# A recurrent mixer in one kernel: early rows normalised on GpSimd, row scales on VectorE alone, and row statistics in another order

## The chip, the core and the metric

One NeuronCore of a Trainium2 chip runs the whole kernel. The metric is the device time of one execution in microseconds. Five engines work from in-order queues of their own and meet only at semaphores: PE (TensorE, matrix products), DVE (VectorE), ACT (ScalarE), POOL (GpSimd) and SP (SyncE, which here only issues DMA transfers).

## What is computed

```python
xn = layernorm(x)                                   # x: 8 x 2048 x 512, over the last axis
d = exp(-exp(time_decay))                           # one rate per column
state[t + 1] = xn[t] + state[t] * d                 # prev[t] = state before row t
v_in, r_in = mix(xn, prev)                          # x * m + prev * (1 - m), with m of v and of r
out = sigmoid(r_in @ Wr.T) * ((v_in @ Wv.T) @ Wo.T)
# second branch: xn and rhs quantised to int8 steps, per row and per column
row = max|xn| / 127;  q = round(xn / row)
g = silu((q @ q_rhs) * row * column_scale)
return x + out * g
```

## The kernel before

The 16384 rows are 128 tiles of 128 rows; a tile is called row t here, since one number per partition belongs to each row. Tiles form groups of four (GT), as a product with the columns across the partitions takes 512 tokens at once: a group's four column chunks are turned, scanned, mixed and split into 16-bit parts, one chunk in each slot. Every engine has a function slot(u, r) and runs it for u = -1 to 127; a loop of 16 slots covers most of them, and a fill written out by hand goes ahead of it, with the preparation of the weights. Nothing but these written orders and the semaphores sets what runs when. In slot u the engines work on different rows, and `live(u, n)` says that row u + n exists:

- DVE: product_back(u) scales the int8 product into f1 (L792); row_sums(u + 12) takes the layer norm's sums (L766); scan(u + 5) runs the recurrence (L736); mix_r_in and mix_v_in (L744, L752); row_moments(u + 12) finishes mean and variance (L771); row_maximum(u + 6) (L776); lower_half_v (L758) after ACT's v_hi; gate_v(u + 1) multiplies the value product with the receptance (L816); row_inverses(u + 6) in odd slots, for two rows (L783).
- ACT: two W operations, chunks times their mix factors (L516, L521), which need the turned rows; sigmoid_f(u) of f1 (L573); integers (L537); normalise(u + 10) writes xn (L542) and needs POOL's row factors; receptance(u + 1) (L577); upper_r and upper_v, the upper parts of the mixes (L526, L532); split_upper (L568), its share of copying xn as 16-bit halves; row_scales(u + 6) in odd slots (L555); scale_rows(u + 4) (L549).
- POOL: the product of sigmoid and f1 (L981), the product with p2 (L985), lower_r (L935), split_lower (L975), the output sum (L996), and in odd slots the row factors of rows u + 11 and u + 12: L950, L957, L964, L966.
- PE: the products R (12 matmuls), VO (12) and F (4) of row u + 1. The first R product of a group waits for each chunk's r_lo of L935.
- SP: turn_halves(u + 9) (a DMA transpose of rows stored before), the load of row u + 15, store_halves(u + 10), turn_rows(u + 4), the store of row u.

From row 8 on a group's rows are turned by DMA: POOL and ACT copy xn as halves, SP stores them and turns them into xT, and the W operation of a group's first chunk, once in four slots, needs all four. Rows 0 to 7 are turned by PE (turn_chunk). In the fill and slot -1 ACT normalises the rows 0 to 9, each behind the row factors of its pair, and rows 8 and 9 are split by ACT and POOL in slot -1 (split_tiles). The scale of a row, max / 127, is written by ACT into lscale; DVE takes its reciprocal into linv, and product_back reads lscale.

Of the kernel before, what the change touches and what calls it, by code (L numbers as in the profile page):

```python
# [42 lines left out]
def mixer_kernel(nc, x, time_decay, mix_k, mix_v, mix_r, Wk, Wv, Wr, Wo, rhs, out):  # L43
# [15 lines left out]
    with ExitStack() as ctx:  # L59
# [6 lines left out]
        def sem(name):  # L66
            return ctx.enter_context(nc.semaphore(name))
# [12 lines left out]
        amax = sb("amax", [P, 2, GT])  # L80
        lscale = sb("lscale", [P, GS, GT])
        linv = sb("linv", [P, GS, GT])
# [88 lines left out]
        wr_ready, wvo_ready, wq_ready = sem("wr_ready"), sem("wvo_ready"), sem("wq_ready")  # L171
        bn_part, stats_done = sem("bn_part"), sem("stats_done")
        rstd_step, rstd_done = sem("rstd_step"), sem("rstd_done")
        xn_done, amax_done, lscale_done, linv_done = sem("xn_done"), sem("amax_done"), sem("lscale_done"), sem("linv_done")
        y_done, q_done = sem("y_done"), sem("q_done")
# [52 lines left out]
        def pairs(u, r, ahead):  # L228

            return (u + ahead) // 2 if isinstance(u, int) else (u - r) // 2 + (r + ahead) // 2  # L230

        def by_dma(u, r, ahead):

            return not (isinstance(u, int) and u + ahead < 2 * GT)
# [29 lines left out]
        def _(sp):  # L264
# [11 lines left out]
            def store_halves(t):  # L276
                g = t // GT
                sp.wait_ge(act_split, t - 2 * GT + 1)
                sp.wait_ge(pool_split, t - 2 * GT + 1)
                if g >= 4:  # L280
                    sp.wait_ge(xT_turned[g % 2], 64 * ((g - 2) // 2))
                sp.dma_start(split_rows[t % (2 * GT), :, :].rearrange("(p h) f -> p h f", h=2),
                             halves[:, t % (2 * GT), :, :, :].rearrange("p h k f -> p h (k f)")).then_inc(split_stored[t % GT], 16)
# [57 lines left out]
        def _(pe):  # L341
# [14 lines left out]
            def turn_chunk(u, r):  # L356
                c = (r + 6) % GT
                g = ((r + 6) // GT) % 2
                wait(pe, xn_done, u + 6 - c + GT)
                wait(pe, scan_done, u + 5)  # L360
                for j in range(GT):
                    last = pe.transpose(XT_ps[r % 2][:, j * P:(j + 1) * P], xn[:, g * GT + j, c * P:(c + 1) * P], ident[:, :])
                last.then_inc(xT_done, 1)
# [112 lines left out]
        def _(act):  # L476
# [73 lines left out]

            def row_scales(u, r):
                ja, ga, gs = (r + 6) % GT, ((r + 6) // GT) % 2, ((r + 6) // GT) % GS
                if ja % 2 == 1:
                    wait(act, amax_done, u + 7)
                    act.activation(lscale[:, gs, ja - 1:ja + 1], amax[:, ga, ja - 1:ja + 1], ACT.Copy,  # L555
                                   scale=1.0 / INT8_MAX).then_inc(lscale_done, 1)

            def rhs_magnitudes():
# [5 lines left out]
            def split_upper(u, r):  # L564
                first = 1 if r % 2 == 1 else 2
                wait(act, xn_done, u + 11)
                wait(act, split_stored[(r + 10) % GT], groups(u, r, 10) * 16 - 32)
                act.copy(row_halves(r, first, HC), row_bits(r, first, HC)).then_inc(act_split, 1)  # L568
# [10 lines left out]
            def slot(u, r):  # L579
# [7 lines left out]
                if live(u, 2):  # L587
                    integers(u, r)
                if live(u, 10):
                    normalise(u, r)  # L590
                if live(u, 1):
                    receptance(u, r)
                if live(u, 5):
                    upper_r(u, r)
                    upper_v(u, r)
                for v, q in split_tiles(u, r):
                    split_upper(v, q)
                if live(u, 6):
                    row_scales(u, r)
                if live(u, 4):  # L600
                    scale_rows(u, r)

            def fill():
# [5 lines left out]
                normalise(*of(3, 10))  # L609
                row_scales(*of(1, 6))  # L610
                act.wait_ge(mix_ready, 1)
# [9 lines left out]
                copy_wo(3)  # L621
                normalise(*of(4, 10))
                rhs_magnitudes()
# [5 lines left out]
                scale_rows(*of(0, 4))  # L629
                normalise(*of(5, 10))  # L630
                upper_wvo(0)
# [4 lines left out]
                mix_x_v(*of(2, 5))  # L636
                row_scales(*of(3, 6))
# [3 lines left out]
                normalise(*of(6, 10))  # L641
                upper_wr(3)
# [3 lines left out]
                integers(*of(0, 2))  # L646
                normalise(*of(7, 10))
                upper_wvo(2)
# [7 lines left out]
                normalise(*of(8, 10))  # L656

# [5 lines left out]
        def _(dve):  # L663
# [109 lines left out]
            def row_maximum(u, r):  # L773
                ja, ga = (r + 6) % GT, ((r + 6) // GT) % 2
                wait(dve, xn_done, u + 7)
# [3 lines left out]
            def row_inverses(u, r):  # L779
                ja, gs = (r + 6) % GT, ((r + 6) // GT) % GS  # L780
                if ja % 2 == 1:
                    wait(dve, lscale_done, pairs(u, r, 6) + 1)
                    dve.reciprocal(linv[:, gs, ja - 1:ja + 1], lscale[:, gs, ja - 1:ja + 1]).then_inc(linv_done, 1)  # L783

            def product_back(u, r):
                wait(dve, F_done, u + 1)
                if isinstance(u, int) and u == 0:
                    dve.wait_ge(rscale_ready, 1)
                if ending(u):
                    dve.wait_ge(out_done, u - 1)  # L790
                F_bank = XT_ps[0] if ending(u) else F_ps
                dve.scalar_tensor_tensor(out=f1[:, r % 2, :], in0=F_bank[:, :], scalar=lscale[:, (r // GT) % GS, r % GT:r % GT + 1],  # L792
                                         in1=rscale[:, :], op0=ALU.mult, op1=ALU.mult).then_inc(f1_done, 1)
# [24 lines left out]

            def slot(u, r):
                if live(u, 0) and not ending(u):  # L820
                    product_back(u, r)
                if closing(u):
                    product_back(u + 1, r + 1)
                if live(u, 12):
                    row_sums(u, r)
                if live(u, 5):
                    scan(u, r)
                if live(u, 12):
                    wait(dve, bn_part, u + 13)
# [12 lines left out]
                if live(u, 5):  # L842
                    lower_half_v(u, r)
                if live(u, 1) and not closing(u):
                    gate_v(u, r)
                if live(u, 6):
                    row_inverses(u, r)
                if ending(u):
                    last_output(u, r)

            def fill():
# [36 lines left out]
                lower_wr(0)  # L888
                row_inverses(*of(1, 6))
                fold_maxima(1)  # L890
                lower_wr(1)
# [12 lines left out]
                scan(*of(3, 5))  # L904
                row_inverses(*of(3, 6))
                mix_r_in(*of(3, 5))
                row_sums(*of(9, 12))
# [15 lines left out]
        def _(pool):  # L923
# [49 lines left out]
            def split_lower(u, r):  # L973
                first = 1 if r % 2 == 1 else 2
                pool.tensor_copy(row_halves(r, 0, first), row_bits(r, 0, first)).then_inc(pool_split, 1)  # L975

            def slot(u, r):

                if live(u, 0) and not ending(u):
                    wait(pool, sf_done, u + 1)  # L980
                    pool.tensor_tensor(sf[:, r % 2, :], sf[:, r % 2, :], f1[:, r % 2, :], ALU.mult).then_inc(silu_done, 1)  # L981
                if live(u, 0) and not ending(u):
# [5 lines left out]
                if live(u, 12) and (r + 12) % 2 == 1:  # L988
                    row_variances(u, r)
                for v, q in split_tiles(u, r):  # L990
                    split_lower(v, q)
                if live(u, 12) and (r + 12) % 2 == 1:
                    row_roots(u, r)
                if live(u, 0) and not ending(u):
                    wait(pool, prod_done, u + 1)
                    pool.tensor_tensor(x_sb[:, r % RING, :], x_sb[:, r % RING, :], sf[:, r % 2, :], ALU.add).then_inc(out_done, 1)  # L996
                if live(u, 12) and (r + 12) % 2 == 1:
# [46 lines left out]
```

## Time and profile before

| | |
|---|---|
| median of 3 runs | 834.27 us (833.5 to 835.04) |
| profiled execution, its own time | 833.85 us |
| its span, first to last instruction | 831.8 us |
| granted TensorE clock, mean of the span | 0.998 |
| busy: PE, DVE, ACT, POOL | 808.6 (97%), 779.2 (94%), 779.0 (94%), 760.6 (91%) us |

The time outside the span is 2.05 us. A busy share is time in which an instruction of the engine was under way; instructions overlap their neighbours a little, so the start of the next one can lie before the end of the last. In the timelines each row begins with its start in the span and its duration; an idle stretch before it and what ended that stand in brackets.

### The profile page before, as it was taken

What the parts mean: (1) busy time and instruction counts of PE and PEld (TensorE: products, weight loads), DVE (VectorE), ACT (ScalarE), POOL (GpSimd) and SP (SyncE); (2) the same over time, 40 slices, a digit from 0 to 9 for tenths busy, and PEclk for the clock granted to TensorE, in tenths of its full rate; (3) what the DMA queues carried; (4) which work ended last, traced back from release to release, by engine and by line L of the source; (5) the groups of instructions that cost most, each with busy time, mean ns of one, the idle gap of its engine ahead of it and who ended that gap; (6) DMA issues with size and microseconds to landing.
All of it is one profiled execution on the core that took longest, in us unless ns stands there. A gap on an engine that the chain in (4) does not pass through costs nothing.

```text
span 831.8 us, 14504 instructions
## 1 busy us (share of the span) xinstructions
PE 808.6 (97%) x3709; PEld 366.2 (44%) x3709; DVE 779.2 (94%) x1258; ACT 779.0 (94%) x1360; POOL 760.6 (91%) x900
## 2 busy tenths in 40 slices
PE   3999999999999999999999999999999999999998
PEld 3544444444444444444444444444444444444444
DVE  7989999999999999999999999999999999999973
ACT  6989999999999999999999999999999999999862
POOL 2669999999999999999999999999999999999885
PEclk9999999999999999999999999999999999999999
DMA  9247877877777777767777777777777777776421
GB/s 323 70 116 187 177 198 191 188 194 194 196 189 194 196 189 195 197 184 198 200 194 190 189 202 186 199 197 192 191 191 201 188 196 194 188 191 159 127 72 56
DMA packets 252802, 151.34 MB, mean 182 GB/s; under 512 B 202460, under 2 KB 202728, under 8 KB 252776
## 3 DMA queue, kind: packets, MB, share of 16 engines
q1 hardware_dynamic: 252752, 151.05, 68.5%
q8 instruction: 8, 0.13, 0.1%
q14 instruction: 18, 0.15, 0.1%
q10 hardware_dynamic: 24, 0.01, 0.0%
HBM read 37.75 MB, written 65.01 MB: 124 GB/s over the span
## 4 chain that ended last, share of the span: by engine, by line
POOL 54%; DMA 15%; issue 14%; PE 10%; ACT 5%; SPq 1%; DVE 1%; POOLq 1%; ACTq 0%; DVEq 0%
POOL gate L981 14%; POOL gate L985 12%; POOL r_lo L935 11%; DMA xT<-split_rows 8%; DMA split_rows<-halves 6%; POOL x_sb L996 6%; POOL halves L975 4%; POOL rstd L957 4%; ACT gate L573 1%; PE R_ps L427 1%; PE R_ps L429 1%; PE R_ps L428 1%; PE VO_ps L429 1%; PE F_ps L441 1%; PE VO_ps L428 1%
## 5 line engine op out<-in xcount | busy, mean ns | idle before, releaser
L427 PE MATMUL R_ps<-wr_hi,r_hi 128*128 128x512 f16 x512 | 194.0, 379 | 5.4 <-ACT gate L577 2.4
L429 PE MATMUL R_ps<-wr_hi,r_lo 128*128 128x512 f16 x512 | 194.0, 379 | 0.0
L428 PE MATMUL R_ps<-wr_lo,r_hi 128*128 128x512 f16 x512 | 194.0, 379 | 0.0
L427 PE MATMUL VO_ps<-wvo_hi,v_hi 128*128 128x512 f16 x512 | 193.6, 378 | 0.3 <-DVE gate L816 0.2
L428 PE MATMUL VO_ps<-wvo_lo,v_hi 128*128 128x512 f16 x512 | 193.6, 378 | 0.0
L429 PE MATMUL VO_ps<-wvo_hi,v_lo 128*128 128x512 f16 x512 | 193.6, 378 | 0.0
L985 POOL TENSOR_TENSOR gate<-gate 128x512 f32<-128x512 f32 x127 | 162.0, 1276 | 18.2
L981 POOL TENSOR_TENSOR gate<-gate 128x512 f32<-128x512 f32 x127 | 161.9, 1275 | 16.9 <-ACT gate L573 15.9
L996 POOL TENSOR_TENSOR x_sb<-x_sb,gate 128x512 f32<-128x512 f32 x127 | 162.0, 1275 | 0.3
L736 DVE TENSOR_TENSOR_SCAN state<-XT,state,xT 128x512 f32<-128x512 f32 x120 | 153.4, 1279 | 6.1 <-ACT W L521 5.6
L935 POOL TENSOR_TENSOR r_lo<-r,r_hi 128x512 f16<-128x512 f32 x128 | 148.7, 1161 | 9.8 <-ACT r_hi L526 9.8
L441 PE MATMUL F_ps<-wq,qT 128*128 128x512 bf16 x508 | 130.4, 379 | 0.0
L542 ACT ACTIVATE xn<-x_sb,nmr,rstd 128x512 f32<-128x512 f32 x128 | 104.2, 816 | 10.9 <-POOL nmr L966 5.8
L816 DVE SCALAR_TENSOR_TENSOR gate<-VO_ps,wback,gate 128x512 f32<-128x512 f32 x127 | 94.3, 743 | 13.7 <-PE VO_ps L429 13.7
L744 DVE SCALAR_TENSOR_TENSOR r<-state,bmix,W 128x512 f32<-128x512 f32 x128 | 95.7, 748 | 11.6 <-DVE state L736 1.3
L792 DVE SCALAR_TENSOR_TENSOR gate<-F_ps,lscale,rscale 128x512 f32<-128x512 f32 x127 | 93.6, 737 | 0.2
L758 DVE TENSOR_TENSOR v_lo<-Y_ps,v_hi 128x512 f16<-128x512 f32 x124 | 85.8, 692 | 7.8 <-ACT v_hi L532 2.4
L752 DVE SCALAR_TENSOR_TENSOR Y_ps<-state,bmix,W 128x512 f32<-128x512 f32 x124 | 92.9, 750 | 0.0
L549 ACT ACTIVATE y<-xn,linv 128x512 int16<-128x512 f32 x128 | 91.9, 718 | 0.0
L766 DVE BATCH_NORM_STATS2 bn<-x_sb 128x6 f32<-128x512 f32 x128 | 87.5, 683 | 3.9 <-DMA x_sb<-in_L_attn_x_dram 3.8
L573 ACT ACTIVATE gate<-gate 128x512 f32<-128x512 f32 x128 | 79.1, 618 | 12.8 <-DVE gate L792 12.7
L516 ACT ACTIVATE W<-xT,amix 128x512 f32<-128x512 f32 x120 | 82.0, 683 | 8.4 <-DMA xT<-split_rows 7.4
(130 smaller groups left out, 1241.3 us busy)
## 6 DMA issues: line engine op xcount, KB each, us to landing
x_sb<-in_L_attn_x_dram SPq DMA_DIRECT2D x128, 256.0 KB, 2.8
out_dram<-x_sb SPq DMA_DIRECT2D x127, 256.0 KB, 2.5
split_rows<-halves SPq DMA_DIRECT2D x120, 256.0 KB, 2.2
yT<-y SPq DMA_TRANSPOSE x128, 2.4
xT<-split_rows SPq DMA_TRANSPOSE x120, 3.3
gate<-in_L_attn_Wo_dram SPq DMA_DIRECT2D x1, 1024.0 KB, 8.1
state<-in_L_attn_Wv_dram SPq DMA_DIRECT2D x1, 1024.0 KB, 10.6
gate<-in_L_attn_Wr_dram SPq DMA_DIRECT2D x1, 1024.0 KB, 12.7
```

The costliest lines, as they stand in the source:

```text
L427: pe.matmul(bank[:, out], hi[:, g, c, cols], w_hi[:, c, out], start=(c == 0), stop=False)
L428: pe.matmul(bank[:, out], hi[:, g, c, cols], w_lo[:, c, out], start=False, stop=False)
L429: last = pe.matmul(bank[:, out], lo[:, g, c, cols], w_hi[:, c, out], start=False, stop=(c == HC - 1))
L441: last = pe.matmul(bank[:, :], qT[:, (r + 1) % GT, c * P:(c + 1) * P], wq[:, c, :], start=(c == 0), stop=(c == HC - 1))
L542: act.activation(xn[:, g * GT + j, 0:H], x_sb[:, ring, :], ACT.Identity, bias=nmr[:, g, j:j + 1], scale=rstd[:, g, j:j + 1]).then_inc(xn_d ...
L736: dve.tensor_tensor_scan(state[:, c, k + 1:k + GTOK + 1], rate[:, c:c + 1].to_broadcast([P, GTOK]), turned(u, r), state[:, c, k:k + 1], AL ...
L744: dve.scalar_tensor_tensor(out=r32[:, p, :], in0=state[:, c, k:k + GTOK], scalar=bmix[:, 1, c:c + 1], in1=tr_ps[:, :], op0=ALU.mult, op1=A ...
L816: dve.scalar_tensor_tensor(out=p2[:, (r + 1) % 2, :], in0=VO_ps[:, :], scalar=wback[:, 0:1], in1=sr[:, (r + 1) % 2, :], op0=ALU.mult, op1= ...
L935: pool.tensor_tensor(r_lo[:, g, c, :], r32[:, p, :], r_hi[:, g, c, :], ALU.subtract).then_inc(r_lo_done, 1)
L981: pool.tensor_tensor(sf[:, r % 2, :], sf[:, r % 2, :], f1[:, r % 2, :], ALU.mult).then_inc(silu_done, 1)
L985: pool.tensor_tensor(sf[:, r % 2, :], sf[:, r % 2, :], p2[:, r % 2, :], ALU.mult).then_inc(prod_done, 1)
L996: pool.tensor_tensor(x_sb[:, r % RING, :], x_sb[:, r % RING, :], sf[:, r % 2, :], ALU.add).then_inc(out_done, 1)
```

## The change

POOL normalises rows 4 to 9: four in the fill, behind their row factors, rows 8 and 9 in slot -1, where it also copies all of their halves by itself; then follow lower_r and the factors of rows 10 and 11. ACT loses these normalises and its share of the copies of rows 8 and 9. PE and SP wait for other semaphores accordingly. ACT's row_scales is gone: DVE takes the reciprocal of the maximum and multiplies it by 127 (row_steps), product_back reads the maximum, and the 1/127 goes into rscale once. In DVE's slot row_sums stands ahead of product_back, row_moments directly behind scan, and row_inverses ahead of gate_v with row_steps behind it. The row factors of a pair keep their places in POOL's slots. The diff, cut to its core (lines in round brackets sum up):

```diff
@@ names and semaphores @@
-        lscale = sb("lscale", [P, GS, GT])
+        arec = sb("arec", [P, GS, GT])
...
+        def pooled(t):
+            return isinstance(t, int) and GT <= t < 10
@@ SP: store_halves @@
-                sp.wait_ge(act_split, t - 2 * GT + 1)
+                if not pooled(t):
+                    sp.wait_ge(act_split, t - 9)
@@ PE: turn_chunk @@
-                wait(pe, xn_done, u + 6 - c + GT)
+                pe.wait_ge(xn_pooled if g == 1 else xn_done, GT)
@@ ACT @@
-            def row_scales(u, r):
-                ja, ga, gs = (r + 6) % GT, ((r + 6) // GT) % 2, ((r + 6) // GT) % GS
-                if ja % 2 == 1:
-                    wait(act, amax_done, u + 7)
-                    act.activation(lscale[:, gs, ja - 1:ja + 1], amax[:, ga, ja - 1:ja + 1], ACT.Copy,
-                                   scale=1.0 / INT8_MAX).then_inc(lscale_done, 1)
...
-                if live(u, 10):
+                own = live(u, 10) and not pooled(u + 10)
+                if own:
                     normalise(u, r)
...
-                for v, q in split_tiles(u, r):
-                    split_upper(v, q)
-                if live(u, 6):
-                    row_scales(u, r)
+                if own:
+                    split_upper(u, r)
...
(fill: normalise(*of(4, 10)) to normalise(*of(8, 10)) and both row_scales go)
-                act.copy(rscale[:, :], F_ps[:, :]).then_inc(rscale_ready, 1)
+                act.activation(rscale[:, :], F_ps[:, :], ACT.Copy, scale=1.0 / INT8_MAX).then_inc(rscale_ready, 1)
@@ DVE @@
             def row_inverses(u, r):
...
-                    wait(dve, lscale_done, pairs(u, r, 6) + 1)
-                    dve.reciprocal(linv[...], lscale[...]).then_inc(linv_done, 1)
+                    wait(dve, amax_done, u + 7)
+                    dve.reciprocal(arec[...], amax[...]).then_inc(arec_done, 1)
+
+            def row_steps(u, r):
+                ja, gs = (r + 6) % GT, ((r + 6) // GT) % GS
+                if ja % 2 == 1:
+                    wait(dve, arec_done, pairs(u, r, 6) + 1)
+                    dve.scalar_tensor_tensor(out=linv[:, gs, ja - 1:ja + 1], in0=arec[:, gs, ja - 1:ja + 1], scalar=INT8_MAX,
+                                             in1=arec[:, gs, ja - 1:ja + 1], op0=ALU.mult, op1=ALU.max).then_inc(linv_done, 1)
...
(product_back: scalar=amax[:, (r // GT) % 2, ...] in place of lscale[:, (r // GT) % GS, ...])
             def slot(u, r):
+                if live(u, 12):
+                    row_sums(u, r)
                 if live(u, 0) and not ending(u):
                     product_back(u, r)
                 if closing(u):
                     product_back(u + 1, r + 1)
                 if live(u, 12):
-                    row_sums(u, r)
+                    wait(dve, bn_part, u + 13)
                 if live(u, 5):
                     scan(u, r)
                 if live(u, 12):
-                    wait(dve, bn_part, u + 13)
+                    row_moments(u, r)
                 if live(u, 5):
                     mix_r_in(u, r)
                     mix_v_in(u, r)
-                if live(u, 12):
-                    row_moments(u, r)
...
+                if live(u, 6):
+                    row_inverses(u, r)
                 if live(u, 1) and not closing(u):
                     gate_v(u, r)
                 if live(u, 6):
-                    row_inverses(u, r)
+                    row_steps(u, r)
...
(fill: a row_steps behind each of the two row_inverses)
@@ POOL @@
             def slot(u, r):
+                if isinstance(u, int) and u == -1:
+                    first_rows()
+                    lower_r(u, r)
+                    row_factors(*of(11, 12))
+                    return
...
+            def normalise(t):
+                j, g = t % GT, (t // GT) % 2
+                pool.wait_ge(rstd_done, t // 2 + 1)
+                pool.tensor_scalar(xn[:, t % (2 * GT), 0:H], x_sb[:, t, :], rstd[:, g, j:j + 1], nmr[:, g, j:j + 1],
+                                   ALU.mult, ALU.add).then_inc(xn_pooled, 1)
+
+            def first_rows():
+                for t in range(2 * GT, 10):
+                    normalise(t)
+                    pool.wait_ge(xn_pooled, t + 1 - GT)
+                    pool.tensor_copy(row_halves(t - 10, 0, HC), row_bits(t - 10, 0, HC)).then_inc(pool_split, 1)
...
                 row_factors(*of(5, 12))
+                normalise(4)
+                normalise(5)
                 row_factors(*of(7, 12))
+                normalise(6)
+                normalise(7)
                 lower_r(*of(0, 5))
```

## Rows read from the trace of the kernel before

**Rows 1.** The page's chain that ended last, shares by engine.
```profile
POOL 54%; DMA 15%; issue 14%; PE 10%; ACT 5%; SPq 1%; DVE 1%; POOLq 1%; ACTq 0%; DVEq 0%
```

**Rows 2.** Timeline of PE, slots 56 and 57, the F products: start, us, instruction.
```profile
400.91 1.03 PE L441 MATMUL F_ps<-wq,qT 128*128 128x512 bf16 x4
...
406.95 1.03 PE L441 MATMUL F_ps<-wq,qT 128*128 128x512 bf16 x4
```

**Rows 3.** Timeline of POOL, L981 of slots 1, 7 and 113.
```profile
60.31 1.27 POOL L981 TENSOR_TENSOR gate<-gate 128x512 f32<-128x512 f32 x1
...
99.36 1.28 POOL L981 TENSOR_TENSOR gate<-gate 128x512 f32<-128x512 f32 x1 [1.35 <-ACT gate L573]
...
747.02 1.29 POOL L981 TENSOR_TENSOR gate<-gate 128x512 f32<-128x512 f32 x1
```

**Rows 4.** Timeline of POOL, slots 56 to 59.
```profile
399.81 1.28 POOL L981 TENSOR_TENSOR gate<-gate 128x512 f32<-128x512 f32 x1
...
405.37 1.27 POOL L981 TENSOR_TENSOR gate<-gate 128x512 f32<-128x512 f32 x1
...
409.27 0.39 POOL L975 COPY halves<-xn 128x256 int16<-128x256 int16 x1
...
411.80 0.20 POOL L966 TENSOR_TENSOR nmr<-mrs,minus_one 128x2 f32<-128x2 f32 x1
411.95 1.28 POOL L981 TENSOR_TENSOR gate<-gate 128x512 f32<-128x512 f32 x1
...
414.60 1.16 POOL L935 TENSOR_TENSOR r_lo<-r,r_hi 128x512 f16<-128x512 f32 x1
415.70 0.61 POOL L975 COPY halves<-xn 128x512 int16<-128x512 int16 x1
...
417.69 1.27 POOL L981 TENSOR_TENSOR gate<-gate 128x512 f32<-128x512 f32 x1
```

**Rows 5.** Timeline of ACT, slots 58 and 59.
```profile
412.03 0.82 ACT L542 ACTIVATE xn<-x_sb,nmr,rstd 128x512 f32<-128x512 f32 x1
...
413.83 0.58 ACT L532 CAST v_hi<-Y_ps 128x512 f16<-128x512 f32 x1
...
415.75 0.69 ACT L516 ACTIVATE W<-xT,amix 128x512 f32<-128x512 f32 x1 [0.20 <-DMA xT<-split_rows]
...
416.99 0.61 ACT L573 ACTIVATE gate<-gate 128x512 f32<-128x512 f32 x1
```

**Rows 6.** Waits, 150 to 750 us: total us, times, longest.
```profile
ACT xn L542 <- POOL nmr L966: 1.4, 9, 0.2
```

**Rows 7.** Timeline of DVE, end of slot 57 and slots 58, 59.
```profile
409.52 0.15 DVE L783 RECIPROCAL linv<-lscale 128x2 f32<-128x2 f32 x1
409.59 0.73 DVE L792 SCALAR_TENSOR_TENSOR gate<-F_ps,lscale,rscale 128x512 f32<-128x512 f32 x1
...
414.44 0.69 DVE L758 TENSOR_TENSOR v_lo<-Y_ps,v_hi 128x512 f16<-128x512 f32 x1
415.05 0.74 DVE L816 SCALAR_TENSOR_TENSOR gate<-VO_ps,wback,gate 128x512 f32<-128x512 f32 x1
415.71 0.74 DVE L792 SCALAR_TENSOR_TENSOR gate<-F_ps,lscale,rscale 128x512 f32<-128x512 f32 x1
416.37 0.68 DVE L766 BATCH_NORM_STATS2 bn<-x_sb 128x6 f32<-128x512 f32 x1
```

**Rows 8.** Timeline of POOL, ACT and DVE around slot -1.
```profile
43.96 0.20 POOL L950 TENSOR_TENSOR vpe<-mv,eps 128x2 f32<-128x2 f32 x1
...
45.28 0.20 POOL L966 TENSOR_TENSOR nmr<-mrs,minus_one 128x2 f32<-128x2 f32 x1
45.51 0.81 ACT L542 ACTIVATE xn<-x_sb,nmr,rstd 128x512 f32<-128x512 f32 x1 [3.23 <-POOL nmr L966]
...
47.48 1.28 DVE L736 TENSOR_TENSOR_SCAN state<-decay,state,XT 128x512 f32<-128x512 f32 x1 [2.43 <-ACT W L521]
...
52.36 0.75 DVE L792 SCALAR_TENSOR_TENSOR gate<-F_ps,lscale,rscale 128x512 f32<-128x512 f32 x1
```

More of the change, by code:

```diff
@@ L171, in mixer_kernel @@
         wr_ready, wvo_ready, wq_ready = sem("wr_ready"), sem("wvo_ready"), sem("wq_ready")
-        bn_part, stats_done = sem("bn_part"), sem("stats_done")
+        bn_part, stats_done, xn_pooled = sem("bn_part"), sem("stats_done"), sem("xn_pooled")
         rstd_step, rstd_done = sem("rstd_step"), sem("rstd_done")
-        xn_done, amax_done, lscale_done, linv_done = sem("xn_done"), sem("amax_done"), sem("lscale_done"), sem("linv_done")
+        xn_done, amax_done, arec_done, linv_done = sem("xn_done"), sem("amax_done"), sem("arec_done"), sem("linv_done")
         y_done, q_done = sem("y_done"), sem("q_done")
@@ L565, in split_upper @@
                 first = 1 if r % 2 == 1 else 2
-                wait(act, xn_done, u + 11)
+                wait(act, xn_done, u + 5)
                 wait(act, split_stored[(r + 10) % GT], groups(u, r, 10) * 16 - 32)
@@ L609, in fill @@
                 normalise(*of(3, 10))
-                row_scales(*of(1, 6))
                 act.wait_ge(mix_ready, 1)
@@ L621, in fill @@
                 copy_wo(3)
-                normalise(*of(4, 10))
                 rhs_magnitudes()
@@ L629, in fill @@
                 scale_rows(*of(0, 4))
-                normalise(*of(5, 10))
                 upper_wvo(0)
@@ L636, in fill @@
                 mix_x_v(*of(2, 5))
-                row_scales(*of(3, 6))
                 act.wait_ge(inverse_spread, 1)
@@ L640, in fill @@
                 upper_wvo(1)
-                normalise(*of(6, 10))
                 upper_wr(3)
@@ L646, in fill @@
                 integers(*of(0, 2))
-                normalise(*of(7, 10))
                 upper_wvo(2)
@@ L653, in fill @@
                 act.wait_ge(scale_spread, 1)
-                act.copy(rscale[:, :], F_ps[:, :]).then_inc(rscale_ready, 1)
+                act.activation(rscale[:, :], F_ps[:, :], ACT.Copy, scale=1.0 / INT8_MAX).then_inc(rscale_ready, 1)
                 upper_wvo(3)
-                normalise(*of(8, 10))
             fill()
@@ L774, in row_maximum @@
                 ja, ga = (r + 6) % GT, ((r + 6) // GT) % 2
-                wait(dve, xn_done, u + 7)
+                if pooled(u + 6):
+                    dve.wait_ge(xn_pooled, u + 7 - GT)
+                elif filling(u):
+                    dve.wait_ge(xn_done, u + 7)
+                else:
+                    wait(dve, xn_done, u + 1)
                 dve.tensor_reduce(amax[:, ga, ja:ja + 1], xn[:, ga * GT + ja, :], AX_X, ALU.max,
@@ L779, in row_inverses @@
             def row_inverses(u, r):
+                ja, ga, gs = (r + 6) % GT, ((r + 6) // GT) % 2, ((r + 6) // GT) % GS
+                if ja % 2 == 1:
+                    wait(dve, amax_done, u + 7)
+                    dve.reciprocal(arec[:, gs, ja - 1:ja + 1], amax[:, ga, ja - 1:ja + 1]).then_inc(arec_done, 1)
+            def row_steps(u, r):
                 ja, gs = (r + 6) % GT, ((r + 6) // GT) % GS
                 if ja % 2 == 1:
-                    wait(dve, lscale_done, pairs(u, r, 6) + 1)
-                    dve.reciprocal(linv[:, gs, ja - 1:ja + 1], lscale[:, gs, ja - 1:ja + 1]).then_inc(linv_done, 1)
+                    wait(dve, arec_done, pairs(u, r, 6) + 1)
+                    dve.scalar_tensor_tensor(out=linv[:, gs, ja - 1:ja + 1], in0=arec[:, gs, ja - 1:ja + 1], scalar=INT8_MAX,
+                                             in1=arec[:, gs, ja - 1:ja + 1], op0=ALU.mult, op1=ALU.max).then_inc(linv_done, 1)
             def product_back(u, r):
@@ L791, in product_back @@
                 F_bank = XT_ps[0] if ending(u) else F_ps
-                dve.scalar_tensor_tensor(out=f1[:, r % 2, :], in0=F_bank[:, :], scalar=lscale[:, (r // GT) % GS, r % GT:r % GT + 1],
+                dve.scalar_tensor_tensor(out=f1[:, r % 2, :], in0=F_bank[:, :], scalar=amax[:, (r // GT) % 2, r % GT:r % GT + 1],
                                          in1=rscale[:, :], op0=ALU.mult, op1=ALU.mult).then_inc(f1_done, 1)
@@ L889, in fill @@
                 row_inverses(*of(1, 6))
+                row_steps(*of(1, 6))
                 fold_maxima(1)
@@ L905, in fill @@
                 row_inverses(*of(3, 6))
+                row_steps(*of(3, 6))
                 mix_r_in(*of(3, 5))
@@ L975, in split_lower, with add_rows @@
                 pool.tensor_copy(row_halves(r, 0, first), row_bits(r, 0, first)).then_inc(pool_split, 1)
+            def add_rows(u, r):
+                wait(pool, prod_done, u + 1)
+                pool.tensor_tensor(x_sb[:, r % RING, :], x_sb[:, r % RING, :], sf[:, r % 2, :], ALU.add).then_inc(out_done, 1)
             def slot(u, r):
+                if isinstance(u, int) and u == -1:
[3 more added lines that the diff above has]
+                    return
+                factors = live(u, 12) and (r + 12) % 2 == 1
                 if live(u, 0) and not ending(u):
@@ L981, in slot @@
                     pool.tensor_tensor(sf[:, r % 2, :], sf[:, r % 2, :], f1[:, r % 2, :], ALU.mult).then_inc(silu_done, 1)
-                if live(u, 0) and not ending(u):
                     wait(pool, p2_done, u + 1)
@@ L987, in slot @@
                     lower_r(u, r)
-                if live(u, 12) and (r + 12) % 2 == 1:
+                if factors:
                     row_variances(u, r)
-                for v, q in split_tiles(u, r):
-                    split_lower(v, q)
-                if live(u, 12) and (r + 12) % 2 == 1:
+                if live(u, 10):
+                    split_lower(u, r)
+                if factors:
                     row_roots(u, r)
                 if live(u, 0) and not ending(u):
-                    wait(pool, prod_done, u + 1)
-                    pool.tensor_tensor(x_sb[:, r % RING, :], x_sb[:, r % RING, :], sf[:, r % 2, :], ALU.add).then_inc(out_done, 1)
-                if live(u, 12) and (r + 12) % 2 == 1:
+                    add_rows(u, r)
+                if factors:
                     row_shifts(u, r)
+            def normalise(t):
[8 more added lines that the diff above has]
+                    pool.tensor_copy(row_halves(t - 10, 0, HC), row_bits(t - 10, 0, HC)).then_inc(pool_split, 1)
             def fill():
```

## The prediction

> **What bounds the kernel now.** I first read the chain that ended last [rows 1]: more than half of the span lies on POOL, and 15% on transfers. Then I asked what PE itself needs. Its F product begins at 400.91 and again at 406.95 [rows 2], so 28 matmuls back to back take 6.04 us. POOL's first multiplication (L981) begins at 60.31 in slot 1 and at 747.02 in slot 113 [rows 3]: 112 slots in 686.71 us, 6.13 each, 12.263 for a pair. PE is therefore 0.09 a slot faster than what sets the pace, and its 97% is a share that hides this.
>
> POOL's timeline of slots 56 to 59 [rows 4] is next. From L981 to L981 an even slot takes 405.37 - 399.81 = 5.56, an odd one, which has the row factors of a pair in it, 411.95 - 405.37 = 6.58. That makes 12.14 a pair without an idle moment. The other 0.12 is the wait at every fourth slot for the DMA transpose of the split rows: ACT's L516 at 415.75 starts late by 0.20 [rows 5], and POOL's L981 of slot 59 then begins at 417.69 and not at 405.37 + 12.14 = 417.51.
>
> So three engines run in a ring with 1% to spare, and the question for every edit is which link of the ring it lengthens. One link is visible already: in 9 places ACT's normalise waits for POOL's last row factor [rows 6]; row 412.03 starts 0.03 after L966 ends at 411.80 + 0.20 [rows 4, 5].
>
> **The change in the slots.** (a) ACT loses row_scales: one operation in each odd slot, about 0.1. It lies behind split_upper; in even slots, which turn out to decide, it isn't there. Worth nothing by itself.
>
> (b) DVE gains row_steps in odd slots. The trace has no such operation; the reciprocal of the same shape holds DVE for 409.59 - 409.52 = 0.07 [rows 7]. Nothing and 0.2 (a wait between dependent small operations) are the ends; gate_v lies between the two, so I take 0.07. In the odd slot DVE is not the last link, as shown below.
>
> (c) row_moments goes between scan and mix_r_in. mix_r_in has to wait for the end of the scan, so this hides some 0.09 of DVE in each slot. It shortens DVE's sum, but DVE then waits at lower_half_v for ACT's v_hi, as it does in even slots now (414.44 is 0.03 after L532's end at 413.83 + 0.58 [rows 5, 7]). Gain: none at this link.
>
> (d) row_sums goes ahead of product_back. This is the costly one. f1 feeds ACT's sigmoid, and the sigmoid feeds POOL's L981. Before, DVE went from gate_v straight to f1; after, the 0.68 us of L766 stand between, which hold DVE for 0.60 (as L758 with 0.69 holds it for 415.05 - 414.44 = 0.61). scan starts no earlier or later for it, since both stood ahead of it anyhow.
>
> Now follow the ring with this in it, from L981 of slot 57 at 405.37. POOL ends L966 at 412.00, 6.63 later [rows 4]. ACT's normalise of slot 58 needs that factor: 412.03. The ACT instructions behind it in order are normalise, receptance, upper_r and upper_v, and upper_v begins at 413.83 (1.80) and ends at 414.41 [rows 5]. DVE: lower_half_v 414.44, gate_v 415.05, free at 415.71 [rows 7]. Today f1 starts there and is done at 416.45, so ACT, which reaches the sigmoid only at 416.99, never waits for it. After the change row_sums starts at 415.71, f1 at 416.31, done at 417.05; the sigmoid starts at 417.08, takes 0.61 (row 416.99), ends 417.69, and POOL starts 0.09 after a sigmoid's end (416.99 + 0.61 to 417.69 [rows 4, 5]): 417.78. L981 to L981 is then 12.41 for the pair, and the chain closes on itself: slot 59 is odd again. It has no slack in it, every link is an engine in order or a wait in the code, and it is longer than POOL's own 12.14. POOL will stand idle 0.27 before each odd slot's L981.
>
> A second ring without POOL is nearly as long: f1 0.74, +0.03, sigmoid, integers, normalise, receptance, upper_r, upper_v, then DVE's lower_half_v, gate_v, row_sums, f1. From the sigmoid's start to the normalise's are two operations of about 0.52 each; so 0.77 + 1.03 + 1.80 + 0.58 + 0.03 + 0.61 + 0.66 + 0.60 = 6.08 in an even slot, 0.14 more in an odd one with both small operations: 12.30. It doesn't decide by itself but leaves little room for unevenness.
>
> Sum over the slots 1 to 113: 56 pairs of 12.41 are 694.96 instead of 686.71, +8.25; the pair to slot 115, the last with row_sums, +0.26. The late transfers are the unknown in it. Of the present 686.71, 56 x 12.14 = 679.84 is POOL's own, 6.9 is lateness. The first three pairs, 60.31 to 99.36 [rows 3], have 39.05 - 36.42 = 2.63 of it, in two groups, so about 1.05 each above the new 12.41: 2.1. The other 4.3 in 26 groups are 0.16 each, below 0.27, and vanish behind the new ring but for a few: 0.5. Ends: 0, if the wider slots also cure the early ones, and 6.9, if transfers stay late behind the new ring. I take 2.6.
>
> PE hides none of that: it overtakes to the point where the first R product of a group needs the last r_lo (L935), which moves with POOL. From about slot 115 on PE runs at its 6.04 to the end, so the whole shift at that place arrives at the end.
>
> **The change in the fill.** ACT stood idle 3.23 us before normalise of row 8 at 45.51, for the factor that POOL finished at 45.48 [rows 8]. With that row on POOL, ACT goes on to the W operations (before: after this normalise) as soon as its weights are done, and DVE's scan, which idled 2.43 before 47.48, can start at about 45.15 (DVE free at 45.05, plus about 0.1 for the added row_steps; DVE has the work of this part back to back). f1 of slot 0 was 52.36 - 47.48 = 4.88 behind that scan; now 0.60 + 0.07 more, less nothing: 50.7. f1 of slot 1 by the second ring 6.08 later, 56.8, and L981 of slot 1 another 0.74 + 0.03 + 0.61 + 0.09 = 1.47: 58.2 in place of 60.31, a gain of 2.1. The five other normalises that leave ACT's fill lie beside PE's weight products and buy nothing of their own.
>
> POOL must keep up with that. The price of a POOL normalise isn't in the trace. Near it are the int16 copy with one input (0.61 for 512 elements, 0.39 for 256) and the two-input product, 1.28 [rows 4]. I take 0.65, since the normalise has one tensor input; ends 0.6 and 1.3. The copy of 1024 elements is 0.39 + 3 x 0.22 = 1.05. The two rows of slot -1 then take 2 x (0.65 + 0.1 + 1.05) = 3.6 from 45.48: 49.1. Behind them queue lower_r (1.10, 414.60 to 415.70) and the factors of rows 10 and 11 (43.96 to 45.48, 1.52): 51.7. ACT's normalise of slot 0 waits for these, and L981 of slot 1 comes 5.78 after them: 57.5, before 58.2. With 1.3 a row it is 58.8 instead, and the gain 1.5. SP's queue: the stores of rows 8 and 9 wait at 49.1 and not at 52; turn_rows behind them is not needed before slot 1. The four rows in POOL's earlier fill fall into its idle stretches. The Trainium skill ("GPSIMD Engine Reference", "Elementwise — side-by-side cycle accounting") gives 1.03 cycles per element for light one-input bodies and 2.6 for two inputs; by it the normalise would be near the copy, and the step of 0.22 for 256 elements [rows 4] is that rate; the two-input price would cost the sum 0.6.
>
> **Sum.** 8.25 + 0.26 + 2.6 - 2.1 = +9.0 on the profiled execution's 833.85 (span 831.8 and 2.05 around it): 842.9. The median shown is 0.42 above that execution: 843.3.
>
> **Rivals.** (1) The lateness of f1 is absorbed, and the fill's 2.1 is all: 832.2. It needs the ring from L966 to L981 to be 0.27 shorter than its rows, or the normalises not to wait for POOL. For it: only 9 waits of 0.16 on average are listed in the 600 us of that view [rows 6], so at most places ACT may have slack there. Against it: DVE and ACT alone still make 12.30, above 12.14. Faster side, decides if a pair stays below 12.30 or so. 0.08. (2) Both rings and the transfers are late in turn, and a pair costs 12.6: 56 x 0.19 = 10.6 more, 851 with the late transfers behind it. For: all four engines have under 0.1 a slot to spare. Against: no engine's own work grows by it. 0.08. (3) The ring is as said, but the fill gives nothing, as POOL's rows 8 and 9 hold up lower_r and the factors by more than worked out: 845.4. 0.06. (4) Gain and loss cancel within the measure: 0.03. The forecast: 0.75.
>
> **Numbers.** Likeliest 843.3. Low end: no late transfers at all (-2.6) and a fill gain 1 us larger: 839.7. High end: all lateness stays (+4.3) and 1.5 for unevenness: 849.1. Rivals 1, 2 and 4 lie outside. 0.2% is 1.7 us, about what a measurement tells from no change. Faster 0.08, same 0.03, slower 0.89.
>
> **What would show it.** L981 of odd slots 12.4 apart, with POOL idle some 0.3 before them and waiting for ACT's sigmoid; ACT's L573 waiting for f1 in odd slots, which it doesn't do now; L981 of slot 1 near 58.2; ACT's first W operation of slot -1 near 42, ahead of the 45.51 at which its idle stretch ends now [rows 8]. If pairs are 12.2 or less, step (d) is wrong; if POOL's idle time is there but ACT waits for transfers, the late transfers were mis-sized.

## The result, and the profile after

The changed kernel takes 841.29 us (median of 4 runs, 841.1 to 841.88), beside 833.88 for the kernel before in the same comparison (4 runs): a ratio of 1.0091, 95% interval 1.0073 to 1.0108. It is slower, by 7.4 us. The profiled execution took 841.1 us with a span of 839.3, 7.5 more than before.

The page's chain that ended last no longer runs through POOL [rows 1] but to and fro between ACT and DVE:

```profile
ACT 32%; DVE 28%; issue 23%; PE 8%; POOL 3%; DMA 3%; ACTq 1%; DVEq 1%; SPq 1%; POOLq 0%
```

POOL's first multiplication, now L996, in slots 1 and 113 (start, us, instruction, and in brackets the idle time before it):

```profile
58.03 1.28 POOL L996 TENSOR_TENSOR gate<-gate 128x512 f32<-128x512 f32 x1 [0.49 <-ACT gate L571]
...
753.97 1.27 POOL L996 TENSOR_TENSOR gate<-gate 128x512 f32<-128x512 f32 x1 [0.24 <-ACT gate L571]
```

Slot 1 starts 2.28 us earlier than before [rows 3]. Of these, 0.57 are not the change's: DVE's first reciprocal for the mix factors (L675, L685 before) stands ahead of everything that was changed and begins at 8.62 here and at 9.19 before. Each profile is one execution, and such starts differ. From slot 1 on 56 pairs take 695.94 us, 12.427 each, where they took 686.71: 9.23 more. In slot 113 the kernel is 6.95 behind, in slot 115 7.20; DVE's last output ends 6.91 behind, and the last stores land another 0.6 later.

Inside the slots, POOL's timeline of slots 57 to 59, then ACT's and DVE's, to be read against [rows 4, 5, 7]:

```profile
406.14 1.27 POOL L996 TENSOR_TENSOR gate<-gate 128x512 f32<-128x512 f32 x1 [0.24 <-ACT gate L571]
...
412.56 0.20 POOL L972 TENSOR_TENSOR nmr<-mrs,minus_one 128x2 f32<-128x2 f32 x1
412.71 1.28 POOL L996 TENSOR_TENSOR gate<-gate 128x512 f32<-128x512 f32 x1
...
418.55 1.27 POOL L996 TENSOR_TENSOR gate<-gate 128x512 f32<-128x512 f32 x1 [0.24 <-ACT gate L571]
```

```profile
412.27 0.60 ACT L542 CAST qT<-yT 128x512 bf16<-128x512 int16 x1
412.79 0.82 ACT L547 ACTIVATE xn<-x_sb,nmr,rstd 128x512 f32<-128x512 f32 x1
...
414.59 0.58 ACT L537 CAST v_hi<-Y_ps 128x512 f16<-128x512 f32 x1
...
417.84 0.63 ACT L571 ACTIVATE gate<-gate 128x512 f32<-128x512 f32 x1 [0.27 <-DVE gate L794]
```

```profile
410.21 0.24 DVE L784 SCALAR_TENSOR_TENSOR linv<-arec 128x2 f32<-128x2 f32 x1
410.37 0.68 DVE L756 BATCH_NORM_STATS2 bn<-x_sb 128x6 f32<-128x512 f32 x1
410.97 0.73 DVE L794 SCALAR_TENSOR_TENSOR gate<-F_ps,amax,rscale 128x512 f32<-128x512 f32 x1
...
415.20 0.69 DVE L748 TENSOR_TENSOR v_lo<-Y_ps,v_hi 128x512 f16<-128x512 f32 x1 [0.27 <-ACT v_hi L537]
...
416.47 0.68 DVE L756 BATCH_NORM_STATS2 bn<-x_sb 128x6 f32<-128x512 f32 x1
417.07 0.73 DVE L794 SCALAR_TENSOR_TENSOR gate<-F_ps,amax,rscale 128x512 f32<-128x512 f32 x1
```

L996 to L996 is 12.41. Follow it: the row factor ends at 412.76, normalise begins at 412.79, upper_v 1.80 later, DVE's L748 at 415.20, row_sums 416.47, f1 417.07, the sigmoid 417.84, POOL 418.55, having idled 0.24. But normalise at 412.79 also begins just when ACT is through with L542 (412.27 and some 0.52): the ring through POOL and the one of ACT and DVE alone end at the same moment. The waits of 150 to 750 us (us in total, times, longest) show the second one in every slot:

```profile
ACT gate L571 <- DVE gate L794: 31.0, 93, 0.4
...
DVE v_lo L748 <- ACT v_hi L537: 24.9, 94, 0.3
POOL gate L996 <- ACT gate L571: 12.6, 48, 0.3
...
ACT W L521 <- DMA xT<-split_rows: 0.5, 2, 0.3
```

ACT waits for f1 93 times, and for transfers only twice. In the fill (timelines of ACT, DVE and POOL), the W operation of slot -1 begins at 41.68, the scan at 44.60 and not 47.48, f1 of slot 0 at 50.48 and not 52.36 [rows 8]; a POOL normalise takes 0.77, a copy of 1024 elements 1.04:

```profile
41.68 0.66 ACT L521 ACTIVATE W<-XT,amix 128x512 f32<-128x512 f32 x1
...
44.60 1.28 DVE L726 TENSOR_TENSOR_SCAN state<-decay,state,XT 128x512 f32<-128x512 f32 x1
...
45.09 0.77 POOL L1016 TENSOR_SCALAR xn<-x_sb,rstd,nmr 128x512 f32<-128x512 f32 x1
45.92 1.04 POOL L1024 COPY halves<-xn 128x1024 int16<-128x1024 int16 x1
...
50.48 0.73 DVE L794 SCALAR_TENSOR_TENSOR gate<-F_ps,amax,rscale 128x512 f32<-128x512 f32 x1
```

### The profile page after: what moved, and what is told of

Its sections match the earlier page's. It is cut to its first block, busy times and chain, and to the rows that moved or that the text cites. A ratio compares the mean times of both kernels' runs of the same rounds, so it can differ in the third digit from the quotient of the medians.

```text
span 839.3 us, 14483 instructions
## 1 busy us (share of the span) xinstructions
PE 806.3 (96%) x3645; PEld 363.1 (43%) x3709; DVE 782.6 (93%) x1322; ACT 760.4 (91%) x1288; POOL 767.4 (91%) x906
## 4 chain that ended last, share of the span: by engine, by line
ACT 32%; DVE 28%; issue 23%; PE 8%; POOL 3%; DMA 3%; ACTq 1%; DVEq 1%; SPq 1%; POOLq 0%
DVE gate L794 8%; DVE bn L756 8%; ACT gate L575 8%; ACT v_hi L537 7%; ACT qT L542 7%; ACT xn L547 5%; DVE gate L818 5%; ACT r_hi L531 3%; DVE linv L784 2%; DMA xT<-split_rows 2%; PE R_ps L432 1%; PE R_ps L434 1%; PE R_ps L433 1%; PE VO_ps L433 1%; PE VO_ps L434 1%
## 5 line engine op out<-in xcount | busy, mean ns | idle before, releaser
L996 POOL TENSOR_TENSOR gate<-gate 128x512 f32<-128x512 f32 x127 | 161.8, 1274 | 25.6 <-ACT gate L571 25.6
L446 PE MATMUL F_ps<-wq,qT 128*128 128x512 bf16 x444 | 116.6, 379 | 3.4
L748 DVE TENSOR_TENSOR v_lo<-Y_ps,v_hi 128x512 f16<-128x512 f32 x124 | 85.7, 691 | 31.5 <-ACT v_hi L537 30.8
L547 ACT ACTIVATE xn<-x_sb,nmr,rstd 128x512 f32<-128x512 f32 x122 | 99.0, 813 | 1.0 <-POOL nmr L972 1.0
L794 DVE SCALAR_TENSOR_TENSOR gate<-F_ps,amax,rscale 128x512 f32<-128x512 f32 x127 | 92.9, 732 | 0.2
L432 PEld LDWEIGHTS R_ps<-wr_hi,r_hi 128*128 128x128 f16 x512 | 49.8, 97 | 96.3 <-issue 36.3
```

The costliest lines, as they stand in the source:

```text
L432: pe.matmul(bank[:, out], hi[:, g, c, cols], w_hi[:, c, out], start=(c == 0), stop=False)
L547: act.activation(xn[:, g * GT + j, 0:H], x_sb[:, ring, :], ACT.Identity, bias=nmr[:, g, j:j + 1], scale=rstd[:, g, j:j + 1]).then_inc(xn_d ...
```

## The experiments

Three questions: is the place of row_sums the cause, which of the two rings holds 12.41, and what is the fill worth? The kernels before and after and the twelve of the experiments in one table: median us, ratio to the kernel before on the same chip with its interval, and from the profile the start of POOL's first multiplication in slots 1 and 113 and the mean pair between them.

| kernel | median | ratio | slot 1 | slot 113 | pair |
|---|---|---|---|---|---|
| before | 834.27 | | 60.31 | 747.02 | 12.26 |
| after | 841.29 | 1.0091 (1.0073 to 1.0108) | 58.03 | 753.97 | 12.43 |
| f1_first | 831.42 | 0.9972 (0.9955 to 0.9988) | 58.20 | 744.51 | 12.26 |
| sums_first_only | 843.58 | 1.0125 (1.0091 to 1.0159) | 60.04 | 756.47 | 12.44 |
| shifts_early | 846.42 | 1.0152 (1.0122 to 1.0182) | 59.54 | 759.19 | 12.49 |
| steps_hidden | 885.32 | 1.0613 (1.0584 to 1.0643) | 58.68 | 797.07 | 13.19 |
| fill_only | 832.67 | 0.9978 (0.9965 to 0.9991) | 56.78 | 742.89 | 12.25 |
| hidden_one | 885.36 | 1.0609 (1.0585 to 1.0634) | 58.89 | 797.79 | 13.19 |
| hidden_one_shifts | 885.38 | 1.061 (1.0586 to 1.0634) | 59.58 | 797.54 | 13.18 |
| f1_first_one | 831.94 | 0.9976 (0.9959 to 0.9993) | 58.45 | 746.11 | 12.28 |
| hidden_psum | 842.44 | 1.0135 (1.012 to 1.0151) | 58.59 | 754.83 | 12.43 |
| hidden_psum_shifts | 848.06 | 1.0205 (1.0189 to 1.022) | 59.78 | 760.78 | 12.52 |
| f1_hidden_psum | 837.57 | 1.0073 (1.0059 to 1.0086) | 58.00 | 750.34 | 12.36 |
| order_back | 829.08 | 0.9979 (0.9961 to 0.9997) | 58.12 | 742.22 | 12.22 |

The kernel before was 834.7 on the chip of the first four, 834.35 on that of the next four, 831.2 on that of the last four; so the ratios are to be compared, not the medians. They don't settle all either: 1.0135 of hidden_psum beside 1.0091 of the changed kernel can lie in the chip, as the changed kernel itself was not run on that one.

**f1_first** undoes the one swap:

```diff
 def slot(u, r):                      # DVE, changed kernel
-    row_sums; product_back; wait bn_part; scan; row_moments
+    product_back; row_sums; wait bn_part; scan; row_moments
```

> The changed kernel with one thing undone: in DVE's slot product_back stands ahead of row_sums again; the moments stay behind the scan. Theory A (row_sums between gate_v and f1 lengthens the ring through ACT's sigmoid): a pair of slots falls from 12.41 to POOL's own 12.14 plus late transfers, some 12.2 to 12.26, and with L981 of slot 1 at 57 to 58 us the kernel takes 829 to 832 us, faster than the kernel before by the gain of the fill. Rival B (the loss comes from what else was added in the slots, the second small operation or the moved moments): pairs stay at 12.4 and the time near 841. The wait for row_sums now stands directly behind it and ahead of the scan, which may hold DVE 0.1 a slot.

831.42: all of the loss is gone and the fill's gain is left. Theory A.

**sums_first_only** puts row_sums ahead of product_back in the kernel before and changes nothing else.

> The kernel before with one thing done: row_sums ahead of product_back in DVE's slot. Theory A: pairs of 12.4 in place of 12.26 and no gain in the fill, so 842 to 845 us. Rival B: the time of the kernel before, 834, or less.

843.58, theory A again. 55 of its 57 pairs to slot 115 are 12.41 to 12.51. Here DVE has one small operation in odd slots instead of two, so its own ring with ACT is shorter, and its waits for f1 come 48 times, once a pair, where the changed kernel has 93:

```profile
ACT gate L573 <- DVE gate L792: 14.2, 48, 0.4
```

In the other slot of each pair ACT waits for POOL's row factor instead: normalise comes 0.1 to 0.2 later behind L537 than in the slots without a factor, and begins 0.02 to 0.04 after the factor's end, in all 48 pairs. POOL's and ACT's timelines:

```profile
414.92 0.20 POOL L966 TENSOR_TENSOR nmr<-mrs,minus_one 128x2 f32<-128x2 f32 x1
415.15 0.81 ACT L542 ACTIVATE xn<-x_sb,nmr,rstd 128x512 f32<-128x512 f32 x1
```

So the ring through POOL's row factor makes 12.41 by itself, as worked out.

**shifts_early**: in POOL's odd slots

```diff
-    add_rows(u, r); row_shifts(u, r)
+    row_shifts(u, r); add_rows(u, r)
```

> The changed kernel, with POOL's row_shifts ahead of the output sum in odd slots, so that ACT's normalise gets its factor 1.2 us earlier. If the ring through POOL's row factor alone sets the 12.41, pairs fall to about 12.25 and the time to 832 or 833. If the ring of DVE and ACT alone (f1, sigmoid to upper_v, lower_half_v to row_sums) is as long, pairs stay at 12.4 and the time at 841, and ACT's normalise no longer begins together with the end of the factor.

The factor is early now: normalise begins 1.13 or more after its end. DVE's f1 of three slots in succession still comes at 402.62, 408.70, 415.01:

```profile
402.62 0.73 DVE L794 SCALAR_TENSOR_TENSOR gate<-F_ps,amax,rscale 128x512 f32<-128x512 f32 x1
...
408.70 0.73 DVE L794 SCALAR_TENSOR_TENSOR gate<-F_ps,amax,rscale 128x512 f32<-128x512 f32 x1
...
415.01 0.73 DVE L794 SCALAR_TENSOR_TENSOR gate<-F_ps,amax,rscale 128x512 f32<-128x512 f32 x1
```

12.39: the second ring alone has that length too. What neither theory had is the further 5 us. In the profile it is 5.22 at slot 113, and 1.52 of that is there before anything that the edit touches (L675 begins at 10.14 and not at 8.62), so no cause in the edit is shown for it. The other 3.7 arise in the slots. The output sum comes later, SP's store of the output waits for it, and turn_halves is queued behind that store; the waits of the two kernels, SP's queue first of the changed kernel, then of this one, then ACT's of this one:

```profile
SPq L336 <- POOL x_sb L985: 8.9, 48, 0.2
```

```profile
SPq L336 <- POOL x_sb L985: 34.2, 48, 0.7
```

```profile
ACT W L521 <- DMA xT<-split_rows: 10.3, 24, 0.6
```

**steps_hidden**: in DVE's slot

```diff
     row_maximum(u, r)
+    row_inverses(u, r); row_steps(u, r)
...
-    row_inverses(u, r); gate_v(u, r); row_steps(u, r)
+    gate_v(u, r)
```

> The changed kernel, with both small operations on the row maxima between row_maximum and lower_half_v, where DVE waits 0.25 us for v_hi anyhow. The ring of DVE and ACT alone becomes some 0.2 shorter a pair, 12.2. If that ring alone sets the pace the time falls to about 831. If the ring through POOL's row factor is as long by itself, pairs stay at 12.4 and the time at 841, with ACT's normalise waiting for POOL's factor in even slots.

885 is 44 us above the higher of the two answers and 54 above the lower. The small operation on 128x2 elements takes 1.10 us, and it ends when POOL's r_lo does (405.48 and 405.47); DVE's and POOL's timelines:

```profile
404.38 1.10 DVE L784 SCALAR_TENSOR_TENSOR linv<-arec 128x2 f32<-128x2 f32 x1
```

```profile
404.31 1.16 POOL L939 TENSOR_TENSOR r_lo<-r,r_hi 128x512 f16<-128x512 f32 x1
```

**hidden_one** has `tensor_scalar(linv, arec, INT8_MAX, None, ALU.mult)` in place of the operation with two inputs; **hidden_one_shifts** has shifts_early's swap as well.

> As steps_hidden, but row_steps multiplies by 127 with one tensor input (a tensor_scalar without the maximum, which never decides since 1/max is positive), in place of an operation with two inputs from SBUF. If the 1.10 us of that small operation in steps_hidden come from its two SBUF inputs while POOL is busy, it now takes 0.15 to 0.2 and hides in the wait for v_hi; the ring of DVE and ACT falls to about 12.2, the ring through POOL's factor holds 12.41, and the time is 841. If the place itself is the trouble (a wait for the maximum), it stays near 885.

> Both rings shortened with row_sums still ahead of f1: the one-input steps hidden ahead of lower_half_v, and POOL's row_shifts ahead of the output sum. If the two rings are all that holds 12.4, pairs fall to 12.2 to 12.3 and the time to 831 to 837, the upper end where the transfers come late as in shifts_early. If a third ring stands at the same length, 841 or more.

One input doesn't help: 1.11 us, to 406.46, with POOL's r_lo ending at 406.43. Hidden_one_shifts tells nothing of the rings, as this wait drowns them.

```profile
405.35 1.11 DVE L784 TENSOR_SCALAR linv<-arec 128x2 f32<-128x2 f32 x1
```

```profile
405.27 1.16 POOL L939 TENSOR_TENSOR r_lo<-r,r_hi 128x512 f16<-128x512 f32 x1
```

**hidden_psum** writes the reciprocals to a free corner of PSUM, at the same place of the order, from slot 3 on. Against hidden_one:

```diff
-    dve.reciprocal(arec[...], amax[...])
-    dve.tensor_scalar(linv[...], arec[...], INT8_MAX, None, ALU.mult)
+    dve.reciprocal(XT_ps[1][:, at:at + 2], amax[...])
+    dve.tensor_scalar(linv[...], XT_ps[1][:, at:at + 2], INT8_MAX, None, ALU.mult)
```

> As hidden_one, with the reciprocals of the maxima kept in PSUM, so that the small multiplication reads nothing from SBUF; it stands at the same place, beside POOL's r_lo. If its 1.11 us come from a port of SBUF that it shares with POOL, it takes 0.2 now, the ring of DVE and ACT falls to about 12.2, the ring through POOL's factor still holds 12.41, and the time is 841. If it has to do with the place or with the write of linv, it stays at 885.

```profile
409.91 0.16 DVE L790 TENSOR_SCALAR linv<-XT 128x2 f32<-128x2 f32 x1
```

```profile
409.83 1.16 POOL L945 TENSOR_TENSOR r_lo<-r,r_hi 128x512 f16<-128x512 f32 x1
...
413.61 0.19 POOL L976 TENSOR_TENSOR nmr<-mrs,minus_one 128x2 f32<-128x2 f32 x1
```

```profile
413.15 0.60 ACT L542 CAST qT<-yT 128x512 bf16<-128x512 int16 x1
413.84 0.82 ACT L547 ACTIVATE xn<-x_sb,nmr,rstd 128x512 f32<-128x512 f32 x1
```

0.16 us beside the same r_lo, and 842 for 885. What held the operation was its reading from SBUF. And the ring of ACT and DVE is shorter now, so ACT, which would be free at 413.66 (L542 and 0.51), waits for POOL's factor (413.80), and a pair is still 12.41: POOL's ring alone once more.

**hidden_psum_shifts** cuts both.

> Both rings shortened, with row_sums still ahead of f1: the small operations hidden as in hidden_psum, and POOL's row_shifts ahead of the output sum. If these two rings are all that holds 12.4, the shortest pairs fall to 12.2 or 12.3 and the time to 832 to 838, depending on how late the transfers come. If a third ring has the same length, pairs stay at 12.4 and the time at 841 or more.

848.06 lies above the 832 to 838 of two rings, in the region that was given to a third one. The shortest pairs do fall, to 12.24, but most are 12.4 to 12.6, with late transfers and PE waiting for r_lo:

```profile
ACT W L521 <- DMA xT<-split_rows: 11.9, 24, 0.7
...
PE R_ps L432 <- POOL r_lo L945: 10.6, 24, 0.5
```

On DVE f1 follows f1 by 6.08 or 6.09, 6.14 and 6.09 in three slots of four, 12.23 a pair, and mostly by 6.4 to 6.8 in the fourth, where ACT waits for the group's transfer. A third ring of 12.4 in every pair would leave no room for 12.23. So there is none of the same kind, but moving row_shifts doesn't give a faster kernel: it pays with the transfers.

**fill_only** gives the kernel before POOL's normalises and copies and leaves scales and DVE's order alone. **order_back** is the changed kernel with DVE's order of the kernel before (product_back, row_sums, scan, wait, mixes, moments). **f1_first_one** and **f1_hidden_psum** are f1_first with the one-input multiplication, and with hidden_psum's placement.

> The kernel before with the fill's part of the change alone: POOL normalises rows 4 to 9 and copies rows 8 and 9; the row scales and DVE's order stay as before. L981 of slot 1 should come near 58 in place of 60.31 and the slots keep 12.26 a pair: 2 us less than the kernel before, 832.5. If the gain of the fill comes from the order of DVE's slots or from the row scales, the time stays with the kernel before.

> f1_first with the one-input multiplication in row_steps. In the slots that operation is 0.1 shorter, on a ring that no longer decides; in the fill it stood beside POOL for 1.01 and 0.39 us. So 0 to 1 us less than f1_first: 830.5 to 831.4, and the best of the versions.

> The changed kernel with DVE's order of product_back, row_sums, scan, mixes, moments as before: against f1_first this takes the moments out from behind the scan (0.09 us more of DVE's time in each slot) and lifts the wait ahead of the scan. DVE isn't the bound with f1 first, so within 1 us of f1_first, 831 to 832.5.

> product_back first and the small operations hidden with PSUM, the order of row_shifts as in the changed kernel. No ring over 12.14 is left but the late transfers: 829 to 831.5, at most 1 us less than f1_first.

fill_only, f1_first, f1_first_one and order_back can't be told apart in time (0.9972 to 0.9979, intervals wide over each other). Each beats both kernels. In slot 1, fill_only is 3.53 us ahead of the kernel before and order_back 2.19; counted from the first reciprocal (L685 or L675, at 9.19, 8.91 and 8.97) it is 3.25 and 1.97. So the row scales on DVE cost 1.3 us of the fill: the three operations that write linv ahead of slot 1 take 0.15, 0.14 and 0.15 in fill_only and 1.02, 0.41 and 0.74 in order_back. order_back then has the shorter pairs, most 12.13, and ACT's only frequent wait is for POOL's factor:

```profile
ACT xn L547 <- POOL nmr L972: 9.3, 44, 0.3
```

f1_hidden_psum missed: 1.0073. DVE has hardly a pause in it and sets most pairs, 12.30 to 12.39, by itself. The wait for row_sums' end stands ahead of the scan in it as in f1_first, and the scan starts 0.80 or 0.72 after row_sums and not 0.60 as in order_back (DVE):

```profile
403.55 0.68 DVE L756 BATCH_NORM_STATS2 bn<-x_sb 128x6 f32<-128x512 f32 x1
404.35 1.28 DVE L726 TENSOR_TENSOR_SCAN state<-XT,state,xT 128x512 f32<-128x512 f32 x1
```

With that same wait f1_first is faster (12.26), and the timelines of DVE show by what. In f1_hidden_psum the reciprocal and the multiplication that waits for it stand one behind the other and hold DVE for 0.21 and 0.08:

```profile
395.32 0.17 DVE L784 RECIPROCAL XT<-amax 128x2 f32<-128x2 f32 x1
395.53 0.16 DVE L790 TENSOR_SCALAR linv<-XT 128x2 f32<-128x2 f32 x1
```

In f1_first gate_v lies between them, and they hold it for 0.07 each. The rest of the slot is the same but for 0.03, so this is the 0.12 of a pair, 12.30 or 12.31 beside 12.18 or 12.19.

## Why the prediction was right, and where it missed

- **The ring through row_sums (step d).** Right in place and size: 12.41 worked out, 12.41 in most pairs; done alone it costs the whole loss (1.0125), undone alone it takes it back (0.9972). POOL idles 0.24 before odd slots, 0.27 was said.
- **Row_steps at 0.07 (step b), and the second ring at 12.30.** Missed. It holds DVE for 0.16 in the slots (410.21 to 410.37), which makes the second ring 12.39, as long as the first. In all 48 odd slots of 150 to 750 us it begins while POOL's copy of halves (L981) is under way and ends with it or up to 0.02 later (410.45, the copy at 410.43); in f1_first, where it mostly comes after the copy, it holds DVE for the 0.07 that was forecast. That the first ring still gives the time is partly luck: 0.03 more here, and the second would be the longer. So each repair of one ring alone leaves the time where it is. ACT waits for f1 in nearly all slots (93 waits in 600 us) and not only in odd ones, as had been said.
- **The moments behind the scan (c), no gain; row_scales off ACT (a), none.** The changed kernel fits both: DVE waits 0.26 on average at L748 in 94 slots, and ACT for f1 in 93. They were not tried by themselves.
- **Late transfers, +2.6.** The mis-sized term. All that the 56 pairs have above 12.41 is 695.94 - 694.96 = 0.98, and it isn't transfers: ACT waits for them 0.5 us in the 600. It lies in two pairs in succession of about 12.48 in every eight; the loop body of 16 slots is as long as eight pairs. In slots 19 and 35, the first of the body, DVE's row_moments (L761) holds it 0.20 and 0.21, in slots 23 and 39 0.13 and 0.12; in slots 20 and 36 ACT's sigmoid begins 0.11 after the end of f1, in 24 and 40 0.03. Why the first slots of the body have this was not found. The early late transfers hardly show either: the first pairs are 12.56 and 12.47, for 13.39 and 13.52 among the first three before. By this term the forecast was 1.6 too high.
- **The fill, -2.1.** Measured 2.28, and that it is so near is partly luck: 0.57 of it is the earlier start, and the parts were not as said. From the first reciprocal on the change brings 1.71, POOL's part alone (fill_only) 3.25, and row_steps gives much of it back (below). The POOL normalise was put at 0.65, near the copy, and is 0.77.
- **The end**: the pair to slot 115 brings 0.25, for 0.26. Of the 7.20 there 6.91 arrive at DVE's last output, so the tail takes back 0.3, and the last stores add 0.6.

In sum 8.25 + 0.98 - 2.28 = 6.95 at slot 113, for 8.75 in the working's terms. The 2.0 between 843.3 and 841.29 are these 1.8, the 0.3 of the tail less the 0.6 of the stores, and 0.5 in the time outside the span (1.8 for 2.05) and in the step from the profiled execution to the median (0.19 for 0.42).

## What to carry to other kernels

Where several engines in order have 1% to spare, add up the closed rings (operation to operation through every queue and back to the same place one period later), not the engines' busy time: an edit that adds no work, only a place in a queue, cost 9 us here. Count every ring near the longest: of two within 0.02 us, one repaired alone gave no faster kernel here. And a move that frees one wait has to be followed through the queue of transfers, where a store that waits holds up what is issued behind it.

## What the runs showed of the hardware

A DVE operation on two elements a partition that reads SBUF can wait for the POOL instruction under way: 1.10 us as SCALAR_TENSOR_TENSOR with two SBUF inputs, 1.11 as TENSOR_SCALAR with one, 0.16 with its input in PSUM, at the same place. RECIPROCAL there takes 0.17 beside the same POOL work. In the fill of the changed kernel row_steps takes 1.01, to 25.82, when POOL's r_lo ends at 25.81; in its slots it takes 0.24, held by the last of POOL's copy. Waiting goes the other way too: a POOL normalise beside DVE's two-input L711 takes 1.27 in place of 0.77. The timelines of DVE and POOL:

```profile
23.36 0.68 DVE L711 TENSOR_TENSOR rinv<-gate 128x512 f32<-128x512 f32 x1
24.81 1.01 DVE L784 SCALAR_TENSOR_TENSOR linv<-arec 128x2 f32<-128x2 f32 x1
```

```profile
23.41 1.27 POOL L1016 TENSOR_SCALAR xn<-x_sb,rstd,nmr 128x512 f32<-128x512 f32 x1
24.65 1.16 POOL L941 TENSOR_TENSOR r_lo<-r,r_hi 128x512 f16<-128x512 f32 x1
...
410.03 0.40 POOL L981 COPY halves<-xn 128x256 int16<-128x256 int16 x1
```

Not every POOL instruction holds it. In f1_first the same operation takes its 0.15 while POOL's L963, on two elements a partition, is under way for 0.70 (DVE and POOL):

```profile
418.53 0.15 DVE L784 SCALAR_TENSOR_TENSOR linv<-arec 128x2 f32<-128x2 f32 x1
...
418.35 0.70 POOL L963 TENSOR_TENSOR rstd<-vpe,neg_half 128x2 f32<-128x2 f32 x1
```

The Trainium skill ("SBUF — State Buffer", "SBUF: two separate sides") calls the port pair that DVE and GpSimd share an exclusive lock, held for a whole instruction, which DVE asks for with two SBUF inputs or in a 2-port mode. The Trainium skill ("VectorE: DVE Perf Modes", "Mode 2×_2P — use both read ports for one tensor") puts a TENSOR_SCALAR from SBUF among the operations with such a mode and excludes PSUM. The ends that coincide, and 1.11 against 0.16, agree; the 0.15 beside the 0.70 of L963 is not what a lock for the whole instruction would give. The prediction priced row_steps without this rule.
